# Score banks that alternate by step, a norm constant folded into its sum of squares, and masks ahead of one reciprocal

### Which function is being tuned?

```python
h = _layernorm(x, axis=-1) * (1 + ca) + sa
# attention of h
normed = x * jax.lax.rsqrt(jnp.mean(x * x, axis=-1, keepdims=True) + EPS)
qkv = normed @ W_qkv.T + b_qkv
scores = jnp.einsum('bqhd,bkhd->bhqk', q, k)
scores = jnp.where(causal_mask, -jnp.inf, scores)
attn = jax.nn.softmax(scores, axis=-2)
z = jnp.einsum('bhqk,bkhd->bqhd', attn, v)
...
x = x + ga * attention
h = _layernorm(x, axis=-1) * (1 + cb) + sb
x = x + gb * moe(h)          # routing by top-k, then experts
```

### What does the change do?

The two banks that a pair's scores use no longer depend on the pair's parity alone but also on the step and the sequence (`side`). The first scores of steps 0 to 2 wait for all masks of the pair before; the wait for the values' copy stands behind the first scores instead of ahead of them. The borrowed banks follow. The sum of squares of the norm takes 1/D and the constant within its own instruction, and the separate operation and its wait go. In step 2 the first masks stand ahead of the reciprocal.

```diff
-    NORM_STEPS = 8
+    NORM_STEPS = 7
...
+        def side(b, u, pair):
+            first = (b + (u == 1) + pair) % 2
+            return pS[2 * first:2 * first + 2]
+
+        def score_banks(g):
+            return side(g // PAIRS, g % PAIRS // 2, g % 2)
+
+        def normed_bank(b):
+            return pS[3] if is_first(b) else side(b - 1, 2, 1)[1]
...
         def scores(pe, g, j):
 
             pe.wait_ge(qk_done, g + 1)
-            if not (isinstance(g, int) and g < 2):
-                pe.wait_ge(s_masked, g * 2 - 2)
+            needed = g * 2 if j % 2 == 0 and j < PAIRS - 2 else g * 2 - 2
+            if needed > 0:
+                pe.wait_ge(s_masked, needed)
...
-                    ins = pe.matmul(pS[j % 2 * 2 + h][:, cols], qk_sb[r, j % 2, 1, keys], qk_sb[r, j % 2, 0, k * P:S],
+                    ins = pe.matmul(score_banks(g)[h][:, cols], qk_sb[r, j % 2, 1, keys], qk_sb[r, j % 2, 0, k * P:S],
...
-                    if u or not is_first(b):
-                        pe.wait_ge(v_done, b * 4 + (2, 3, 4, 4)[u])
                     if u == 3 and not is_first(b):
                         pe.wait_ge(x_added, b)
                     if u == 3 and not below(b, 2):
                         pe.wait_ge(exp_done, b - 1)
+                    scores(pe, g, 2 * u)
+                    if u < 3 and (u or not is_first(b)):
+                        pe.wait_ge(v_done, b * 4 + (2, 3, 4)[u])
                     if u == 2 and not below(b, 2):
                         pe.wait_ge(rT_done, b - 1)
-                    scores(pe, g, 2 * u)
...
-                        values(pe, b, par, 2, pS[0])
+                        values(pe, b, par, 2, side(b, u, 0)[0])
...
-                        dve.tensor_tensor_reduce(hmul[:, k, :], hmod[:, k, :], hmod[:, k, :], 1.0, 0.0, ALU.mult,
-                                                 ALU.add, sumsq[:, k:k + 1]).then_inc(norm_step, 1)
-                    dve.wait_ge(norm_step, base + 7)
-                    dve.tensor_scalar(ms_eps[:], sumsq[:], 1.0 / D, RMS_EPS, ALU.mult, ALU.add).then_inc(norm_step, 1)
+                        dve.tensor_tensor_reduce(hmul[:, k, :], hmod[:, k, :], hmod[:, k, :], 1.0 / D, RMS_EPS, ALU.mult,
+                                                 ALU.add, ms_eps[:, k:k + 1]).then_inc(norm_step, 1)
...
+                    if u == 2:
+                        mask_and_min(g, 2 * u)
                     if u:
                         sums(g - 1, 2 * u - 1)
                     elif not is_first(b):
                         sums(g - 1, PAIRS - 1)
-                    mask_and_min(g, 2 * u)
+                    if u != 2:
+                        mask_and_min(g, 2 * u)
```

More of the change, by code:

```diff
@@ L178, in adaln_block_kernel @@
         rstd = sb("rstd", [P, KT])
-        sumsq = sb("sumsq", [P, KT])
         ms_eps = sb("ms_eps", [P, KT])
@@ L428, in adaln_block_kernel @@
         pG, pU, pAN, pT, pM = (banks[0], banks[2]), (banks[1], banks[3]), banks[4], banks[5:7], banks[7]
-        pRT, pRL, pTail = banks[2], banks[0], banks[7][:, 2 * P:4 * P]
+        pTail = banks[7][:, 2 * P:4 * P]
+        def side(b, u, pair):
[5 more added lines that the diff above has]
+            return pS[3] if is_first(b) else side(b - 1, 2, 1)[1]
         SEQ_STEPS = 5
@@ L500, in logits, with logits_out @@
             ins.then_inc(logit_ps, 1)
-        def logits_out(act, s):
+        def logits_out(act, s, src):
             act.wait_ge(logit_ps, s + 1)
-            act.activation(sig[:, s % 2].rearrange("p k e -> p (k e)"), pRL[:, 0:KT * E], ACT.Exp, scale=-1.0).then_inc(exp_done, 1)
+            act.activation(sig[:, s % 2].rearrange("p k e -> p (k e)"), src[:, 0:KT * E], ACT.Exp, scale=-1.0).then_inc(exp_done, 1)
         def last_logits_out(act):
@@ L1653, in transpose_normed @@
             for k in range(KT):
-                ins = pe.transpose(pS[3][:, k * P:(k + 1) * P], normed[:, k, :], ident[:])
+                ins = pe.transpose(normed_bank(b)[:, k * P:(k + 1) * P], normed[:, k, :], ident[:])
             ins.then_inc(nT_ps, 1)
@@ L1768, in sequence @@
                         pe.wait_ge(s_masked, g * 2 + 2)
-                        values(pe, b, par, 3, pS[0])
+                        values(pe, b, par, 3, side(b, u, 0)[0])
                         if not below(b, 2):
-                            input_transposes(pe, b - 2, par, pS[1])
+                            input_transposes(pe, b - 2, par, side(b, u, 0)[1])
                     elif u == 2:
@@ L1776, in sequence @@
                             pe.wait_ge(s_masked, g * 2 + 2)
-                            transpose_att(pe, b - 1, pS[1])
+                            transpose_att(pe, b - 1, side(b, u, 0)[1])
                         pe.wait_ge(s_masked, g * 2 + 4)
@@ L1781, in sequence @@
                         if not below(b, 2):
-                            logits(pe, b - 2, pRL)
+                            logits(pe, b - 2, side(b, u, 0)[0])
                         if not below(b, 3):
-                            places_in(pe, b - 3, 1 - par, pRT)
+                            places_in(pe, b - 3, 1 - par, side(b, u, 1)[0])
                             if b - 3 == COUNTED:
-                                totals(pe, COUNTED, pRT)
+                                totals(pe, COUNTED, side(b, u, 1)[0])
                     elif not is_last(b):
@@ L1790, in sequence @@
                         pe.wait_ge(s_masked, g * 2 + 2)
-                        values(pe, b + 1, 1 - par, 0, pS[0])
-                        values(pe, b + 1, 1 - par, 1, pS[1])
+                        values(pe, b + 1, 1 - par, 0, side(b, u, 0)[0])
+                        values(pe, b + 1, 1 - par, 1, side(b, u, 0)[1])
                     if q == last_q:
@@ L1826, in normed_hi @@
                 act.wait_ge(nT_ps, b + 1)
-                act.activation(nT_hi[:, par], pS[3][:, 0:S], ACT.Copy).then_inc(nT_hi_done, 1)
+                act.activation(nT_hi[:, par], normed_bank(b)[:, 0:S], ACT.Copy).then_inc(nT_hi_done, 1)
             def queries_keys_out(g, j, bank):
@@ L1879, in sequence @@
                     if u == 1 and not below(b, 2):
-                        input_out(act, b - 2, pS[1][:, 0:S])
+                        input_out(act, b - 2, side(b, u, 0)[1][:, 0:S])
                     if u == 2 and not below(b, 2):
-                        logits_out(act, b - 2)
+                        logits_out(act, b - 2, side(b, u, 0)[0])
                     if u == 2 and not below(b, 3):
                         if b - 3 == COUNTED:
-                            totals_out(act, 0, pRT)
-                        places_out(act, b - 3, pRT)
+                            totals_out(act, 0, side(b, u, 1)[0])
+                        places_out(act, b - 3, side(b, u, 1)[0])
                     if q == last_q:
@@ L1923, in norm @@
                     for k in range(KT):
-                        dve.tensor_tensor_reduce(hmul[:, k, :], hmod[:, k, :], hmod[:, k, :], 1.0, 0.0, ALU.mult,
-                                                 ALU.add, sumsq[:, k:k + 1]).then_inc(norm_step, 1)
-                    dve.wait_ge(norm_step, base + 7)
-                    dve.tensor_scalar(ms_eps[:], sumsq[:], 1.0 / D, RMS_EPS, ALU.mult, ALU.add).then_inc(norm_step, 1)
+                        dve.tensor_tensor_reduce(hmul[:, k, :], hmod[:, k, :], hmod[:, k, :], 1.0 / D, RMS_EPS, ALU.mult,
+                                                 ALU.add, ms_eps[:, k:k + 1]).then_inc(norm_step, 1)
             def normed_lo(b, par):
                 dve.wait_ge(nT_hi_done, b + 1)
-                dve.tensor_tensor(nT_lo[:, par], pS[3][:, 0:S], nT_hi[:, par].bitcast(F32), ALU.subtract).then_inc(nT_lo_done, 1)
+                dve.tensor_tensor(nT_lo[:, par], normed_bank(b)[:, 0:S], nT_hi[:, par].bitcast(F32), ALU.subtract).then_inc(nT_lo_done, 1)
             def value_rows(b, par, chunk, bank):
@@ L1957, in mask_and_min @@
                         cols = slice(0, S) if k == 0 else slice(S, SW)
-                        ins = dve.tensor_tensor_reduce(s_sb[:, n, cols], pS[j % 2 * 2 + h][:, cols], causal[:, cols], 1.0, 3e38,
+                        ins = dve.tensor_tensor_reduce(s_sb[:, n, cols], score_banks(g)[h][:, cols], causal[:, cols], 1.0, 3e38,
                                                        ALU.add, ALU.min, smin[:, n, k:k + 1])
@@ L1999, in sequence @@
                     if u == 0:
-                        value_rows(b, par, 2, pS[0])
+                        value_rows(b, par, 2, side(b, u, 0)[0])
                         if not below(b, 3):
@@ L2003, in sequence @@
                     if u == 1:
-                        value_rows(b, par, 3, pS[0])
+                        value_rows(b, par, 3, side(b, u, 0)[0])
                         if not below(b, 3):
@@ L2007, in sequence @@
                     if u == 2 and not is_first(b):
-                        residual(b - 1, pS[1])
+                        residual(b - 1, side(b, u, 0)[1])
```

(4 more changed lines are left out.)

### What did one profiled run look like?

One profiled execution on the slowest core, in us unless ns is written; L12 is line 12 of the kernel. 1 busy time (PEld: TensorE's weight loads), 2 busy tenths in 40 slices (PEclk: granted clock), 3 DMA queues, 4 the chain that ended last, 5 costly groups with the idle time before them and its releaser, 6 DMA issues.

```text
span 1412.2 us, 36932 instructions
## 1 busy us (share of the span) xinstructions
PE 1365.7 (97%) x11022; PEld 1183.6 (84%) x11022; DVE 1094.7 (78%) x4925; ACT 969.3 (69%) x3362; POOL 914.2 (65%) x1797
## 2 busy tenths in 40 slices
PE   6999999999999999999999999999999999999997
PEld 4788888888888888888778777899999999999997
DVE  4778888888888888888888887767777666666665
ACT  3998998988989989989888987344333343343342
POOL 2657767767778778778777776666654444444453
PEclk9999999999999999999999999999999999999999
DMA  7500011110111111111110102221111111111110
GB/s 189 151 28 23 25 44 23 30 40 24 38 31 24 40 29 24 39 29 24 42 28 23 39 23 45 40 53 37 42 42 36 41 37 29 36 37 33 39 35 9
DMA packets 76411, 56.51 MB, mean 40 GB/s; under 512 B 32735, under 2 KB 69954, under 8 KB 76224
## 3 DMA queue, kind: packets, MB, share of 16 engines
q1 hardware_dynamic: 65120, 35.75, 9.6%
q0 software_dynamic: 11104, 18.44, 5.6%
HBM read 37.00 MB, written 19.03 MB: 40 GB/s over the span
## 4 chain that ended last, share of the span: by engine, by line
PE 54%; DVE 18%; POOL 15%; ACT 6%; issue 5%; DMA 1%; SPq 0%; POOLq 0%; DVEq 0%
PE bank L971 12%; DVE s_sb L1958 9%; PE bank L442 9%; PE bank L444 8%; PE bank L443 8%; PE bank L959 6%; PE bank L1679 5%; ACT s_sb L1841 4%; PE bank L1698 4%; POOL token_ids L653 3%; POOL vn L1504 2%; DVE zT_lo L1944 2%; DVE hmul L1924 1%; DVE v_sb L1939 1%; POOL rstd L466 1%
## 5 line engine op out<-in xcount | busy, mean ns | idle before, releaser
L1841 ACT ACTIVATE s_sb<-s_sb,smin 128x256 f32<-128x256 f32 (+1 forms) x1024 | 454.9, 457 | 87.6 <-DVE smin L1958 87.6
L1958 DVE CUSTOM_DVE_ANT_0 s_sb<-bank,causal 128x256 f32<-128x256 f32 (+1 forms) x1024 | 296.2, 351 | 6.5 <-PE bank L1679 4.8
L1504 POOL TENSOR_TENSOR vn<-v_sb,rz 128x256 f32<-128x256 f32 x256 | 157.9, 621 | 152.0 <-DVE rz L1949 150.5
L1061 ACT ACTIVATE act_sb<-bank 128x512 f32<-128x512 f32 x138 | 82.5, 598 | 207.8 <-PE bank L444 207.7
L1679 PE MATMUL bank<-qk_sb 64*128 64x256 f32 (+1 forms) x2048 | 202.1, 337 | 11.5 <-DVE v_sb L1939 11.5
L1841 ACT ACTIVATION_READ_ACCUMULATOR s_sb<-s_sb,smin 128x1 f32 x1024 | 206.5, 202 | 0.0
L1679 PEld LDWEIGHTS bank<-qk_sb 64*128 64x128 f32 x2048 | 166.1, 187 | 47.0 <-DVE v_sb L1939 18.7
L799 POOL DMA_INDIRECT out_dram<-y_sb,ids_sb x69 | 71.9, 1042 | 201.9 <-DVE y_sb L1171 188.7
L1698 PE MATMUL bank<-s_sb,vn 128*64 128x256 f32 (+1 forms) x2048 | 195.4, 332 | 2.7 <-POOL vn L1504 2.7
L971 PE MATMUL bank<-wd,hidT 128*128 (+1 forms) x1518 | 181.3, 275 | 1.1 <-ACT hidT L1074 0.7
L442 PE MATMUL bank<-wgu_hi,hT_hi 128*128 (+1 forms) x483 | 180.6, 374 | 0.5 <-DVE prod_an L1156 0.5
(11 more groups left out here) (259 smaller groups left out, 3341.3 us busy)
## 6 DMA issues: line engine op xcount, KB each, us to landing
mod_bc<-mod_table SPq DMA_DIRECT2D x32, 192.0 KB, 3.0
mod_bc<-mod_rows SPq DMA_DIRECT2D x32, 128.0 KB, 3.0
token_rows<-hrow SPq DMA_DIRECT2D x32, 128.0 KB
token_rows<-x_all SPq DMA_DIRECT2D x32, 128.0 KB
token_rows<-mod_bc SPq DMA_DIRECT2D x32, 128.0 KB
stage<-in_L_attn_W_qkv_dram SPq DMA_DIRECT2D x1, 1536.0 KB, 8.8
token_rows<-cw SPq DMA_DIRECT2D x32, 48.0 KB, 1.7
ids_sb<-token_ids,place_sb POOLq DMA_INDIRECT x72, 2.7
```

The costliest lines, as they stand in the source:

```text
L1504: pool.tensor_tensor(vn[:, j % 4].rearrange("p k (h d) -> p k h d", d=DH), v_sb[:, :, j * P:(j + 1) * P].rearrange("p k (h d) -> p k h d", ...
L1841: ins = act.activation(s_sb[:, n, cols], s_sb[:, n, cols], ACT.Exp, bias=smin[:, n, k:k + 1], scale=-1.0, accum_out=zsum[:, j % 4, k, h:h ...
L1958: ins = dve.tensor_tensor_reduce(s_sb[:, n, cols], pS[j % 2 * 2 + h][:, cols], causal[:, cols], 1.0, 3e38, ALU.add, ALU.min, smin[:, n, k: ...
```

### How long did it take before?

| | before |
|---|---|
| median of 3 runs | 1415.28 us |
| the profiled execution: time, span | 1413.88 us, 1412.2 us |
| TensorE matmul busy | 1365.7 us (97%) |
| VectorE busy | 1094.7 us (78%) |
| ScalarE busy | 969.3 us (69%) |
| GpSimd busy | 914.2 us (65%) |
| 460 to 660 us: PE, DVE, ACT, POOL busy | 196.60, 171.37, 177.67, 150.25 us of 200 |
| granted TensorE clock in that stretch | 1.00 |

### What was predicted before the run?

It took TensorE's stops for the values' copy and VectorE's masks to bound attention sequences: 0.35 us saved in each of 30 sequences, 10.5 us, giving 1404.5 us, range 1396 to 1412.

### What happened to the run time?

The kernel needs nearly the same time, 0.42% less.

The changed kernel took 1408.62 us (median of 6 runs, 1406.75 to 1409.78) beside 1414.31 us for the kernel before in the same measurement (1413.56 to 1415.81). The ratio is 0.9958 with a 95% interval of 0.9948 to 0.9969: 0.42% faster, about 6 us. The profiled execution has a span of 1405.0 us instead of 1412.2 us.

A forecast was written before the change was run, and what follows sets the result against it.

The forecast's parts named there:

- The stop of the scores for the values' copy disappears: Attention, third step of a sequence: alternating banks remove the scores' wait for VectorE's copy, 14.3 us over 23 times in 600 us.
- It is worth 0.45 us a sequence, less what the masks take back: TensorE's matmul gap at that stop, 0.45 us a sequence, partly lost because the transposes still wait for VectorE's masks.
- VectorE's stretch up to the third step's last mask gets up to 0.47 us shorter: VectorE loses the `ms_eps` operation (0.37 us), and one reciprocal of about 0.1 us moves behind the first masks.
- Therefore a sequence gains about 0.35 us: Net gain per attention sequence, estimated between 0.1 and 0.5 us; over 30 sequences in steady state 10.5 us.
- GpSimd waited for the mean square only once, so it won't be much earlier: Where VectorE's stretch meets GpSimd, part of the gain should be lost, as GpSimd waited for `ms_eps` only once.
- The way to a slower time: Waiting for all masks of the pair before costs TensorE 0.1 us in each of 128 steps: 1428 us; slower got 0.03.
- The later reciprocal does no harm: The reciprocal moved behind the first masks delays GpSimd's scaled values, which were said to have room.
- The expert stage is untouched: The stage behind attention was predicted to stay untouched by the change.

### Why the kernel got faster, and by half of what was forecast

**The main cause: the wait of GpSimd for the mean square is gone.** In the kernel before, VectorE summed the squares, waited for the sums, and scaled them in an operation of its own on 128x2 numbers; GpSimd stood 0.14 us for it in each of the 18 plain sequences in the middle of the attention stage. With the mean and the constant folded into the sum, and no other edit, the kernel took 0.9960 of the time before (0.9947 to 0.9974); the whole change took 0.9958 (0.9948 to 0.9969). The alternating banks alone took 0.9997 (0.9988 to 1.0006).

The fold took 0.49 us out of VectorE's way: from the second sum of squares to the values' copy behind it are 0.70 us before (511.21 to 511.91) and 0.21 us after (507.98 to 508.19). Only 0.14 us of it counted in a plain sequence, because GpSimd was still at its scaled values (`vn`) until then: in the changed kernel the last of them starts at 508.07 and takes 0.66 us, and the power (`rrms`) starts at 508.69.

**Why so small a wait counts.** GpSimd's operations from the fourth step of one sequence to the one-hot codes (the routing of tokens to experts) in the second step of the next follow each other with hardly a gap. The codes hold TensorE's placement products, behind them come TensorE's scores of the fourth step, these hold the masks and the reciprocal on VectorE, and the reciprocal releases GpSimd's scaled values (`vn`). That loop can be followed from start to start in every plain sequence (means of 18 in us, rounded):

| stretch of the loop | before | before, one more GpSimd operation | before with the fold | changed |
|---|---|---|---|---|
| `vn` to the power `rrms` | 14.90 | 14.90 | 14.78 | 14.76 |
| power to the end of the last code | 4.73 | 5.22 | 4.75 | 4.73 |
| to the placement products | 0.06 | 0.06 | 0.06 | 0.06 |
| to the scores of the fourth step | 2.42 | 2.42 | 2.43 | 2.43 |
| to their first mask | 1.00 | 1.00 | 1.00 | 1.00 |
| to the reciprocal | 2.83 | 2.83 | 2.83 | 2.83 |
| to `vn` | 0.25 | 0.25 | 0.25 | 0.25 |
| a sequence | 26.19 | 26.68 | 26.10 | 26.05 |

The change acts in the first stretch alone, where GpSimd waited for the mean square. With one more operation on GpSimd, 0.51 us of its stream, the second stretch and the sequence became 0.49 us longer, and the kernel took 1.0075 of its time (1.0060 to 1.0091).

The codes held TensorE before the change, too, though no idle time shows it: from the routing products to the placement products it was 0.52 us in the mean, and 0.37 us in the changed kernel once GpSimd's expert weights were moved behind the codes. TensorE coming earlier, as the banks alone allow, runs into the codes.

**The forecast** was 1404.5 us, 10.5 us less, with a range of 1396 to 1412; measured were 1408.62 us, 5.7 us less. The direction was right and the time lies inside the range, in part by luck: the forecast took its gain from the banks and from VectorE's way to the masks, and in the plain sequences the gain came from GpSimd. Point by point:

- *The stop of the scores for the values' copy disappears.* Right: 14.3 us of waits are gone. *It is worth 0.45 us a sequence, less what the masks take back.* This step failed. With the banks alone it is worth nothing: the wait for masks ahead of the transposes grew from 8.2 to 17.9 us over the same 600 us. With fold and order alone, and the banks of before, the kernel took 0.9957 of the time before, as with the banks.
- *VectorE's stretch up to the third step's last mask gets up to 0.47 us shorter.* The size is about right, and its terms are not: from the start of the second sum of squares to the start of that mask it is 4.51 us before (511.21 to 515.72) and 3.99 us after (507.98 to 511.97), 0.52 less. The folded operation and its wait gave 0.49 us where the forecast had 0.37. The reciprocal gave nothing, as it only moved from ahead of the first pair's masks to ahead of the second pair's (511.00) and is still in the stretch. An operation on the group ranks became 0.38 us shorter, which the forecast didn't have, and VectorE now stands 0.24 us for TensorE's scores. *Therefore a sequence gains about 0.35 us.* This is the term that was mis-sized: 0.14 us in the plain sequences and 0.35 us only in the seven late ones. There VectorE also builds the tile table, its masks hold the transposes, and the codes end well ahead of the placement products (0.52 us in the mean before, 0.24 us after), so more of VectorE's gain counts. That it is just the 0.35 us of the forecast is luck, as the terms differ.
- *GpSimd waited for the mean square only once, so it won't be much earlier.* The list of waits shows only the longer ones; the starts show 0.14 us in each plain sequence. The forecast used that line as a reason for a loss, and it was the size of the whole gain in a plain sequence.
- *The way to a slower time: asking for all masks of the pair before costs 0.1 us in each of 128 steps, and the kernel takes 1428 us.* It did not come: from 160 to 760 us no wait of the scores for masks is listed in the changed kernel, nor with the banks alone. The sum was also too high, as the last of four steps does not ask; 96 steps would give 9.6 us and 1425 us.
- *The later reciprocal does no harm.* Right: without the reordering the changed kernel has the same ratio (0.9958) and the same plain sequence (26.05 us).
- *The expert stage is untouched.* Right within 0.33 us.

TensorE was busy for 97% of the span before and after, and yet it was held in each sequence. The Trainium skill says in "Perfetto Trace Analysis", Identifying the Most-Contended Engine, that the busy time of matmuls is not a good measure of how close TensorE is to its limit, because they are pipelined. The trace agrees: the hold of the placement products before was hidden under four routing products of 0.53 us in all that still counted as busy. The same page advises, under Optimizing Tensor Performance, Matmuls, to let independent groups of matmuls rotate through PSUM banks so that one is read out while the next is filled. By that section the banks should help; here they took the wait away, and the time stayed the same (0.9988 to 1.0006), since the codes came no earlier.

**What comes next.** With GpSimd's expert weights moved behind the codes, the changed kernel lost its wait for the codes, and the ratio stayed 0.9957; a plain sequence took 26.07 us instead of 26.05. A second loop is about as long. Its chain of work takes 9.96 us on GpSimd from `vn` to the end of `sel`, 1.29 us on VectorE, 11.67 us on ScalarE's exponentials and copies, and 3.15 us on VectorE back to `vn` (444.10 to 470.17). The chain of the changed kernel itself goes this way in some sequences and through the codes in others. So relieving GpSimd behind `sel` alone brings nothing. Its work from `vn` to `sel` is on both loops, and to shorten that was not tried; nor was whether the banks pay then.

### What carries over to other kernels?

A stop in front of one group of matmuls is worth its length only if nothing else holds the same engine a little later; before counting it, look at when each later releaser ends (here masks and one-hot codes, both within 0.2 us of their users), and follow the loop from one repetition to the next. An engine that is busy 65% can still set the pace; adding one short operation to it and reading the length of a repetition tells this at once. Where two loops are equally long, an edit to a part that only one of them has shows nothing, and the parts of a change have to be run alone to see which one pays.

### What did the runs show of the hardware?

VectorE operations became long where GpSimd worked beside them. The fourth operation on the group ranks, 128x32, took 0.57 us in the kernel before (mean of 18: 566 ns) and 0.19 us in the changed one (mean of 19: 192 ns). Before, it started at 512.95, 0.10 us after GpSimd's normed rows (512.85 to 513.46), and ended just behind them, at 513.52; after, it starts at 509.23, 0.24 us ahead of them:

```profile
509.23 0.19 DVE L556 TENSOR_TENSOR gt<-gt,ge 128x32 f32<-128x32 f32 x1
```

```profile
509.47 0.61 POOL L1506 TENSOR_TENSOR normed<-hmod,rrms 128x256 f32<-128x256 f32 x1
```

With the banks alone it still took 545 ns in the mean of 18, with the fold alone 192 ns, so it follows the moment at which the two meet. Of the 18 with the banks alone, 17 took 562 ns or more, and the one that happened to start 0.02 us ahead of GpSimd's rows took 192 ns. The first sum of squares, which reads the same rows twice, shows it in both kernels: 0.69 us before and 0.68 us after, where it started 0.08 us behind GpSimd's `vn`, and 0.28 us for the second of the same shape. The Trainium skill states in "GPSIMD Engine Reference", Specifications, that GpSimd's way into SBUF is shared with VectorE and contended by VectorE instructions with two SBUF inputs; this operation has two, and the trace agrees with its 0.38 us.

Within a trace the plain sequences repeat far better than whole runs do: they take 26.17 to 26.21 us in the kernel before and 26.02 to 26.08 us in the changed kernel and in the one with fold and order alone, against a spread of 3 us between whole runs of the changed kernel. A step of 0.14 us is clear there. A difference of 0.05 us between two single traces is not, as it is also what 1 to 2 ns more on each GpSimd operation add up to.
